# A cross-attention kernel: the last key chunk's three products in two mixing matmuls of 256 columns, its rows laid out by GpSimd, and a shorter norm

**Profiler page.** One profiled execution on the slowest core, in us unless ns is written; L12 is line 12 of the kernel. 1 busy time (PEld: TensorE's weight loads), 2 busy tenths in 40 slices (PEclk: granted clock), 3 DMA queues, 4 the chain that ended last, 5 costly groups with the idle time before them and its releaser, 6 DMA issues.

```text
span 304.5 us, 7366 instructions
## 1 busy us (share of the span) xinstructions
PE 296.4 (97%) x1924; PEld 270.4 (89%) x1924; DVE 218.6 (72%) x574; ACT 249.2 (82%) x1227; POOL 215.4 (71%) x331
## 2 busy tenths in 40 slices
PE   7999999999999999999999999999999999999992
PEld 8999898999999988999999998999999989999982
DVE  3777897776666996666666976666668976666684
ACT  4999798988887798888887788899885987878770
POOL 1678733988887547888885777988885576666754
PEclk9999999999999999999999999999999999999999
DMA  7950000111111011111111101111111111111000
GB/s 213 343 176 3 3 0 24 58 43 52 53 52 41 29 55 55 54 52 52 53 52 52 53 22 54 50 38 49 52 52 54 53 53 54 52 51 31 25 31 34
DMA packets 18764, 17.67 MB, mean 58 GB/s; under 512 B 1840, under 2 KB 18736, under 8 KB 18736
## 3 DMA queue, kind: packets, MB, share of 16 engines
q1 hardware_dynamic: 18736, 17.36, 18.6%
HBM read 13.16 MB, written 4.19 MB: 57 GB/s over the span
## 4 chain that ended last, share of the span: by engine, by line
PE 91%; ACT 3%; DVE 2%; issue 1%; POOL 1%; POOLq 0%; DVEq 0%
PE o_bank L419 35%; PE s_bank L388 33%; PE t_bank L407 11%; PE s_bank L299 2%; PE t_bank L299 2%; PE s_bank L305 1%; PE t_bank L328 1%; PE t_bank L375 1%; ACT probs L510 1%; PE o_bank L299 1%; ACT vo_all L494 1%; PE s_bank L328 1%; PE o_bank L375 1%; DVE neg_max L721 1%; PE o_bank L328 1%
## 5 line engine op out<-in xcount | busy, mean ns | idle before, releaser
L510 ACT ACTIVATE probs<-s_bank,neg_max 128x77 f32<-128x77 f32 x512 | 160.1, 348 | 40.6 <-DVE neg_max L721 40.4
L896 POOL TENSOR_TENSOR probs<-probs,inv_sum 128x462 f32<-128x462 f32 (+1 forms) x94 | 85.6, 923 | 54.5 <-DVE inv_sum L726 54.5
L388 PE MATMUL s_bank<-a_room,xt 128*128 128x462 f32 (+1 forms) x576 | 121.1, 355 | 0.0
L510 ACT ACTIVATION_READ_ACCUMULATOR probs<-s_bank,neg_max 128x1 f32 x512 | 116.9, 228 | 0.0
L419 PE MATMUL o_bank<-vo_room,pt 128*128 128x256 f32 (+1 forms) x640 | 115.9, 335 | 0.1
L419 PEld LDWEIGHTS o_bank<-vo_room,pt 128*128 128x128 f32 x640 | 101.3, 188 | 15.0 <-ACT pt L518 0.5
L388 PEld LDWEIGHTS s_bank<-a_room,xt 128*128 128x128 f32 x576 | 94.7, 189 | 5.8 <-issue 0.2
L721 DVE TENSOR_REDUCE neg_max<-s_bank 128x6 f32<-128x462 f32 (+1 forms) x96 | 55.4, 577 | 12.6 <-PE s_bank L388 12.0
L726 DVE RECIPROCAL inv_sum<-exp_sum 128x6 f32<-128x6 f32 (+1 forms) x96 | 17.4, 181 | 52.6 <-ACT probs L510 52.6
L659 DVE TENSOR_TENSOR pt<-t_bank,pt 128x512 fp32r<-128x512 f32 (+1 forms) x96 | 51.6, 593 | 0.0
L518 ACT ACTIVATE pt<-t_bank 128x512 fp32r<-128x512 f32 (+1 forms) x96 | 44.1, 547 | 1.1 <-PE t_bank L407 1.1
(11 more groups left out here) (95 smaller groups left out, 252.0 us busy)
## 6 DMA issues: line engine op xcount, KB each, us to landing
xt_raw<-in_x_t_dram SPq DMA_DIRECT2D x32, 128.0 KB, 2.0
x_res<-in_x_dram SPq DMA_DIRECT2D x32, 128.0 KB, 2.0
out_dram<-o_tile SPq DMA_DIRECT2D x32, 128.0 KB, 1.7
raw_k<-in_L_xattn_W_K_dram SPq DMA_DIRECT2D x4, 256.0 KB, 4.7
raw_q<-in_W_Q_t_dram SPq DMA_DIRECT2D x4, 256.0 KB, 6.3
raw_v<-in_L_xattn_W_V_dram SPq DMA_DIRECT2D x4, 256.0 KB, 6.8
raw_o<-in_L_xattn_W_O_dram SPq DMA_DIRECT2D x4, 256.0 KB, 7.3
ctx_raw<-in_ctx_t_dram SPq DMA_DIRECT2D x1, 308.0 KB, 3.1
```

Of the source, the lines that this page charges most:

```text
L388: last = nc.tensor.matmul(s_bank[s][:, 0:hi - lo], xt[par][:, st, c, :], a_rows[:, bass.ds(a_slot(b, mv) * ND + c, 1), lo:hi].rearrange("p ...
L510: last = nc.scalar.activation(probs[par][:, h * LK:(h + 1) * LK], s_bank[s][:, (h - h0) * LK:(h - h0 + 1) * LK], ACT.Exp, bias=neg_max[:, ...
L896: nc.gpsimd.tensor_tensor(view, view, inv_sum[:, par, h0:h1].unsqueeze(2).to_broadcast([P, h1 - h0, LK]), ALU.mult).then_inc(scaled, 1)
```

**Old kernel.**

| | before |
|---|---|
| time, median of 3 (lowest to highest) | 306.42 us (305.94 to 309.0) |
| profiled execution: its time / its span | 306.46 us / 304.5 us |
| TensorE busy, granted clock | 296.4 us (97%), 0.998 |
| ScalarE / VectorE / GpSimd busy | 249.2 / 218.6 / 215.4 us |
| chain that ended last: TensorE's share | 91% (o_bank L419 35%, s_bank L388 33%, t_bank L407 11%) |
| all of TensorE's idle time by releaser | 1.5 us at the start, 0.4 us for probs L896, 0.3 us issue |
| GpSimd, mean of one: L896 (probs) / L916 (128x256) / L904 (rstd) | 923 / 740 / 554 ns |
| GpSimd, mean of one 128x1 operation, L902 and L910 | 188 and 187 ns |

**Reference program.**

```python
Qh = (Q @ W_Q).reshape(B, Lq, H, D_K).transpose(0, 2, 1, 3)
Kh = (K @ W_K).reshape(B, Lk, H, D_K).transpose(0, 2, 1, 3)
Vh = (V @ W_V).reshape(B, Lk, H, D_V).transpose(0, 2, 1, 3)
scores = jnp.einsum('bhqd,bhkd->bhqk', Qh, Kh) / jnp.sqrt(jnp.float32(D_K))
attn = jax.nn.softmax(scores + mask, axis=-1)            # mask: -1e9 above the diagonal
ctx = jnp.einsum('bhqk,bhkd->bhqd', attn, Vh)
x = Q + ctx.transpose(0, 2, 1, 3).reshape(B, Lq, H * D_V) @ W_O
mu = jnp.mean(x, axis=-1, keepdims=True)
var = jnp.mean(jnp.square(x - mu), axis=-1, keepdims=True)
out = (x - mu) * jax.lax.rsqrt(var + 1e-5) * ln_gamma + ln_beta      # float32 throughout
```

**Modification.** The last chunk's 80 rows leave 48 of 128 partitions unused. The change fills them: the weights' upper part repeats rows, so that one matmul of 256 columns does two of the three products for some rows, and two such matmuls do all three. For this, 48 columns of the probabilities are repeated (`padded`) ahead of the last transpose, for every tile; the last bank's scaling on GpSimd is cut in two operations (head 15, then heads 10 to 14); VectorE splits the last bank's low part in three operations; and once for each batch GpSimd writes the last chunk's moving rows in three operations (`rest_rows_first`, `rest_rows_second`), on which the first mixing of the batch waits. The norm on GpSimd loses the negated mean and the addition of epsilon; the latter goes to VectorE. In the very first step VectorE takes the third bank's maximum earlier.

```diff
@@ TensorE, mix @@
+                        rest = c == NC - 1
...
+                        if after_vo is not None and rest:
+                            pe.wait_ge(rest_first if s == HI else rest_second, after_vo // NV + 1)
+                        if rest:
+                            moving = rest_slot(s)
+                        else:
+                            moving = vo_wide[:, c, 0:2 * D if s == HI else D]
-                        last = nc.tensor.matmul(o_bank[par][:, 0:wide], pt[par][:, s, c, :], vo_wide[:, c, 0:wide],
+                        last = nc.tensor.matmul(o_bank[par][:, 0:moving.shape[-1]], pt[par][:, s, c, :], moving,
                                                 start=(s == HI and c == 0), stop=(s == LO and c == NC - 1))
@@ TensorE, turn @@
+                    if j == NT - 1:
+                        pe.wait_ge(padded, n + 1)
@@ VectorE @@
-            def turned_lo(n, par):
-                for j in range(NT):
+            def turned_lo(n, par, banks=range(NT)):
+                for j in banks:
                     dve.wait_ge(pt_hi, NT * n + j + 1)
+                    if j == NT - 1:
+                        c = NC - 2
+                        minus_hi(pt[par][:, LO, c, :], t_bank[j][:, 0:P], pt[par][:, HI, c, :])
+                        low = P - BLOCK
+                        minus_hi(pt[par][0:low, LO, c + 1, :], t_bank[j][0:low, P:2 * P], pt[par][0:low, HI, c + 1, :])
+                        nc.vector.tensor_copy(pt[par][low:, LO, c + 1, :], pt[par][0:BLOCK, HI, c + 1, :]).then_inc(pt_lo, 1)
+                        return
...
                 nc.vector.bn_aggr(mean_var[:, par, :], bn_raw[:, par, :]).then_inc(stats_done, 1)
+                dve.wait_ge(stats_done, n + 1)
+                nc.vector.tensor_scalar(var_eps[:, par, :], mean_var[:, par, 1:2], LN_EPS, None, ALU.add).then_inc(ln_small, 1)
...
+                if scores_first:
+                    turned_lo(n, par, range(1))
+                    max_bank(n + 1, 1 - par, 2)
+                    turned_lo(n, par, range(1, NT))
@@ GpSimd @@
+            def scale_heads(par, h0, h1):
+
+                view = probs[par][:, h0 * LK:h1 * LK].rearrange("p (h k) -> p h k", k=LK)
+                return nc.gpsimd.tensor_tensor(view, view, inv_sum[:, par, h0:h1].unsqueeze(2).to_broadcast([P, h1 - h0, LK]), ALU.mult)
...
+                if s < NS - 1:
+                    scale_heads(par, h0, h1).then_inc(scaled, 1)
+                    return
+                scale_heads(par, H - 1, H).then_inc(scaled_end, 1)
+                scale_heads(par, h0, H - 1).then_inc(scaled, 1)
+                pool.wait_ge(scaled_end, n + 1)
+                once, again = doubled(probs[par])
+                nc.gpsimd.tensor_tensor(again, once, ones[:, 0:1].to_broadcast([P, TWICE]), ALU.mult).then_inc(padded, 1)
+
+            def rest_rows_first(b):
+
+                pool.wait_ge(padded, T * b + 1)
+                pool.wait_ge(vo_lo, NV * (b + 1))
+                low = rest_slot(HI)[0:BLOCK].bitcast(F32)
+                nc.gpsimd.tensor_tensor(rest_slot(LO)[P - BLOCK:], low, ones[0:BLOCK].to_broadcast([BLOCK, D]),
+                                        ALU.mult).then_inc(rest_moved, 1)
+                pool.wait_ge(rest_moved, b + 1)
+                high = rest_slot(LO)[0:REST].bitcast(F32)
+                nc.gpsimd.tensor_tensor(rest_slot(HI)[0:REST], high, ones[0:REST].to_broadcast([REST, D]),
+                                        ALU.mult).then_inc(rest_first, 1)
+                pool.wait_ge(rest_first, b + 1)
+
+            def rest_rows_second(b):
+
+                pool.wait_ge(rest_set, 3)
+                edge = rest_slot(LO)[2 * BLOCK:P - BLOCK]
+                nc.gpsimd.tensor_tensor(edge, edge.bitcast(F32), in_rest[2 * BLOCK:P - BLOCK].to_broadcast([BLOCK, D]),
+                                        ALU.mult).then_inc(rest_second, 1)
+                pool.wait_ge(rest_second, b + 1)
...
-                nc.gpsimd.tensor_tensor(var_eps[:], mean_var[:, par, 1:2], eps[:], ALU.add).then_inc(ln_small, 1)
...
-                nc.gpsimd.tensor_tensor(neg_mean[:], mean_var[:, par, 0:1], minus_one[:], ALU.mult)
...
-                nc.gpsimd.tensor_scalar(z[:], y[par][:], neg_mean[:], rstd[:], ALU.add, ALU.mult).then_inc(ln_z, 1)
+                nc.gpsimd.tensor_scalar(z[:], y[par][:], mean_var[:, par, 0:1], rstd[:], ALU.subtract, ALU.mult).then_inc(ln_z, 1)
@@ GpSimd, order @@
-            for n in range(2):
-                for s in range(NS):
-                    scale_bank(n, n, s)
+            for s in range(NS):
+                scale_bank(0, 0, s)
+            rest_rows_first(0)
+            scale_bank(1, 1, 0)
+            pool.wait_ge(scaled, NS + 1)
+            rest_rows_second(0)
+            for s in range(1, NS):
+                scale_bank(1, 1, s)
...
                 step(4 * b + 3, 1)
+                rest_rows_first(b + 1)
+                rest_rows_second(b + 1)
                 step(4 * b + 4, 0)
```

More of the change, by code:

```diff
@@ L45, in build @@
     HKP = NC * P
+    REST = HK - (NC - 1) * P
+    TWICE = P - REST
+    BLOCK = 32
+    assert TWICE == REST - BLOCK and P - BLOCK >= REST and 2 * BLOCK < REST < 3 * BLOCK
     KB = B * LK
@@ L131, in build @@
         minus_half = sb("minus_half", [P, 1], F32)
-        minus_one = sb("minus_one", [P, 1], F32)
-        eps = sb("eps", [P, 1], F32)
+        ones = sb("ones", [P, 1], F32)
+        in_rest = sb("in_rest", [P, 1], F32)
         neg_max = sb("neg_max", [P, 2, H], F32)
@@ L138, in build @@
         mean_var = sb("mean_var", [P, 2, 2], F32)
-        neg_mean = sb("neg_mean", [P, 1], F32)
-        var_eps = sb("var_eps", [P, 1], F32)
+        var_eps = sb("var_eps", [P, 2, 1], F32)
         rstd = sb("rstd", [P, 1], F32)
@@ L151, in build @@
         out_sent = [sem(f"out_sent{i}") for i in range(2)]
-        zeroed, consts = sem("zeroed"), sem("consts")
+        consts, rest_set = sem("consts"), sem("rest_set")
         ctx_hi, ctx_hi_dve, ctx_lo = sem("ctx_hi"), sem("ctx_hi_dve"), sem("ctx_lo")
@@ L162, in build @@
         vo_made, vo_hi, vo_hi_dve, vo_lo = (sem(n) for n in ("vo_made", "vo_hi", "vo_hi_dve", "vo_lo"))
+        vo_padded, rest_moved, rest_first, rest_second = (sem(n) for n in ("vo_padded", "rest_moved", "rest_first", "rest_second"))
+        scaled_end, padded = sem("scaled_end"), sem("padded")
         masked = sem("masked")
@@ L216, in key_chunk, with doubled, rest_slot, last_slots @@
             return rows[:, c * P:(c + 1) * P]
+        def doubled(rows):
+            return rows[..., HK - TWICE:HK], rows[..., HK:HKP]
+        def rest_slot(s):
+            return vo[:, s, NC - 1, :]
+        def last_slots(s):
+            four = vo_room[:, 2 * (NC - 2) * D:].rearrange("p (k n) -> p k n", n=D)
+            return four[:, 0:4:3, :] if s == HI else four[:, 1:3, :]
         def a_slot(b, part):
@@ L372, in vo_banks @@
                     for c in (2 * g, 2 * g + 1):
+                        if first and c == NC - 1:
+                            pe.wait_ge(vo_padded, 1)
                         for dc in range(ND):
@@ L412, in mix @@
                 for s, done in ((HI, pt_hi), (LO, pt_lo)):
-                    wide = 2 * D if s == HI else D
                     for c in range(NC):
+                        rest = c == NC - 1
                         if c % 4 == 0:
@@ L528, in vo_bank_hi @@
                 act.wait_ge(vo_made, NV * b + g + 1)
-                nc.scalar.activation(vo[:, HI, 2 * g:2 * g + 2, :], vo_bank[g][:].rearrange("p (c n) -> p c n", c=2),
-                                     ACT.Copy).then_inc(vo_hi, 1)
+                out = last_slots(HI) if g == NV - 1 else vo[:, HI, 2 * g:2 * g + 2, :]
+                nc.scalar.activation(out, vo_bank[g][:].rearrange("p (c n) -> p c n", c=2), ACT.Copy).then_inc(vo_hi, 1)
             def batch(b, last):
@@ L654, in _ @@
         def _(dve):
-            nc.vector.memset(probs[0][:, HK:HKP], 0.0)
-            nc.vector.memset(probs[1][:, HK:HKP], 0.0).then_inc(zeroed, 1)
             def minus_hi(out_lo, value, hi):
@@ L744, in statistics @@
             def statistics(n, par):
-                dve.wait_ge(zeroed, 1)
+                dve.wait_ge(consts, 4)
                 dve.wait_ge(bn_done, n + 1)
                 nc.vector.bn_aggr(mean_var[:, par, :], bn_raw[:, par, :]).then_inc(stats_done, 1)
+                dve.wait_ge(stats_done, n + 1)
+                nc.vector.tensor_scalar(var_eps[:, par, :], mean_var[:, par, 1:2], LN_EPS, None, ALU.add).then_inc(ln_small, 1)
             def last_scale(n, par, s):
@@ L756, in last_scale @@
                                         ALU.mult).then_inc(scaled_dve, 1)
+                if s == NS - 1:
+                    dve.wait_ge(scaled_dve, NS - 1)
+                    once, again = doubled(probs[par])
+                    nc.vector.tensor_copy(again, once).then_inc(padded, 1)
             def last_norm(n, half, par):
@@ L783, in vo_low, with step @@
```

(53 more changed lines are left out.)

**Estimate beforehand.** The prediction took TensorE, busy for 97% of the span, to bound the kernel. Saved mixing columns (-3.4 us) and three changes of batch (+3.3 us) summed to about nothing: 306.2 us, range 303.2 to 308.6.

**After the run.** New time over old: 1.0439, so slower.

| | before | after |
|---|---|---|
| time, median of six runs (lowest to highest) | 306.33 us (305.85 to 309.0) | 319.87 us (318.6 to 321.9) |
| ratio to before, 95% interval | | 1.0439 (1.0412 to 1.0467): slower |
| profiled execution: its time / its span | 306.46 / 304.5 us | 321.9 / 320.0 us |
| six ordinary tiles of the first batch, from mixing to mixing | 47.46 us, 7.91 each | 49.22 us, 8.20 each |
| two tiles at the first change of batch | 18.21 us | 21.85 us |

A forecast was written before the change was run, and what follows sets the result against it.

The forecast's parts named there:

- its terms, -3.4 and +3.3 us: Whole kernel: 3.4 us saved by fewer mixing columns, 3.3 us lost at three changes of batch; sum about nothing.
- A tile loses 256 mixing columns: TensorE's mixing, every tile: 256 of 7,680 columns go; 3.7 to 3.9 us over 32 tiles, counted as 3.4 us.
- No wait in an ordinary tile: Ordinary tile: GpSimd's 0.8 us free takes some 0.6 us of split scaling and padding, so TensorE does not wait.
- the prediction's slower case: GpSimd's row operations take 0.9 us each, VectorE's low parts delay every tile by 0.1 us: 310 us, chance 0.14.
- The norm gives back 2 x 0.19 us: GpSimd's norm, every tile: returns 2 x 0.19 us against the added split scaling and padding.
- Three operations of GpSimd at a change of batch: GpSimd between `vo` low parts and scaling: up to 0.74 us each; changes of batch cost about 1.1 us each.
- TensorE had no slack there: Change of batch: TensorE's weight loads waited 0.24 us between transposes, so scaling arriving 1.2 us later or more delays it.
- The changes of batch as a whole: Three changes of batch at about 1.1 us each: 3.3 us lost in all.

**Why the prediction was wrong.**

The prediction said 306.2 us, within 303.2 to 308.6, with a chance of 0.14 for slower by over 1%; its terms, -3.4 and +3.3 us, give 306.3. It was 319.87 us against 306.33, a ratio of 1.0439 (1.0412 to 1.0467).

The main cause is that the change put work on two engines whose rounds end only tenths of a us ahead of TensorE's, while it shortened TensorE's round by 0.1 us. VectorE's round for one tile (reciprocal of bank 2, the third bank of scores, then maxima, residual, statistics, low parts, maximum of bank 2, ScalarE's exponentials, reciprocal) went from 7.21 to 8.04 us without idle time, against 7.91 us that TensorE needed for a tile before: of the 0.8 us some 0.5 is the last low part in three operations, 0.2 epsilon. Idle time that the profile puts down to no engine comes on top in some rounds, up to 0.35 us: two rounds in a row took 8.37 and 8.04 us, and an ordinary tile 8.20. GpSimd's chain from the first scaling to the last grew by z, from 0.56 to 1.23 us, and lost two operations of 0.19 us. With z adding the negated mean again and the low part in one operation, the kernel took 308.48 us; with z's edit alone 318.24, with the low part's alone 314.88. So neither alone explains the loss; together they are 11.4 of 13.5 us, and the larger part is VectorE's: 9.8 us once z is fast, 5.0 while it is slow.

Point by point:

- A tile loses 256 mixing columns, worth 3.4 us in all: right, a little too large. Where TensorE bounded the tiles again, an ordinary tile took 7.82 us instead of 7.91, 0.09 us less, 2.8 us over 32 tiles.
- No wait in an ordinary tile, since GpSimd has 0.8 us free: this step failed, and it is the one that matters. It followed GpSimd alone. The time from maximum to reciprocal on VectorE was never added up, though the operations added to it were in the diff; it had at most 0.7 us to spare and got 0.8. The price was 0.2 to 0.3 us in an ordinary tile, and more than that at the changes of batch. In the prediction's slower case VectorE's low parts did stand, but with 0.1 us a tile and no row behind it, and the 310 us of that case lay outside the stated range.
- The norm gives back 2 x 0.19 us on GpSimd: failed. The two small operations went, but z by subtraction takes 1.23 us where z by addition took 0.56, so the norm grew by 0.3 us a tile. With the norm part of the change alone (z subtracting, and epsilon on VectorE) the kernel took 310.48 us, ratio 1.0127 (1.0105 to 1.0149). The prediction counted nothing for z, although its form had changed.
- Three operations of GpSimd at a change of batch cost 1.1 us each time: right in mechanism and size, measured apart. They took 0.61, 0.61 and 0.66 us, where up to 0.74 was allowed. Left out, they brought 308.48 down to 306.05 us, and two tiles there from 19.6 to 18.5 to 18.7 us. That TensorE had no slack there was read from a weight load that waited 0.24 us, which the profile puts down to issue and not to GpSimd.
- The changes of batch as a whole were far too small in the sum. In the profiled execution the three cost 9.8 us and not 3.3: 4.3 us stay with z adding and the low part in one operation, about 2.5 us are the lower clock (an estimate), and the other 3.0 us are what the slow z and the longer low parts cost there.
- Not foreseen: after TensorE stood still for 1.25 and 0.40 us at a change of batch, it was granted 0.57 of its clock over the next 4 us, and six score matmuls took 2.66 instead of 1.50 us. After the same waits at the second change the clock stayed full.

The clock is not the main cause. The mean granted clock in the six executions of the changed kernel ran from 0.985 (321.9 us) to 0.998 (318.8 us), and the fastest took 318.6 us at 0.997, 12.3 us above the kernel before. So about 1 us of the 13.5 is the clock's, an estimate from these executions.

What stays open: it was not tried whether GpSimd's split scaling and padding alone cost anything; with VectorE and z mended, ordinary tiles went at TensorE's pace with them in place. And 306.05 us without the rows is 0.3 us under the kernel before, where 2.8 us of saved columns were to be seen: the changes of batch still took 0.3 to 0.5 us more each there, the ordinary tiles behind them gave back 0.7 us of their gain, and why was not traced.

**What to carry to other kernels.**

In a pipeline whose main engine is 97% busy, add up the closed round of every other engine (its queue, with what it waits for in the middle) before work is moved to it: VectorE was 72% busy and had at most 0.7 us of a 7.9 us tile to spare. When an operation changes its form, its old duration is no estimate; fewer instructions may take longer. Two chains that end close together have to be mended together: each edit alone showed 1.6 and 5.0 us, both 11.4 us.

**What the runs showed of the hardware.**

- GpSimd's tensor_scalar of 128x256 float32 took 559 to 584 ns as add then multiply (five kernels), and 1,226 to 1,229 ns as subtract then multiply (three kernels); 1,245 ns where the mean was first copied to a tile of its own, so the place of the operand is not what made it slow.
- Fewer partitions saved no time on GpSimd: multiplying 32x256 elements took 608 ns and 80x256 took 611 ns. On VectorE the subtractions of 128x128 and 96x128 took 278 and 277 ns and a copy of 32x128 took 271 ns, against 415 ns for the subtraction of 128x256 in one.
- The Trainium skill, "GPSIMD Engine Reference", 3.1, puts a two-input elementwise operation at about half of VectorE's speed. The trace agrees roughly: 746 ns on GpSimd for 128x256 (z times gamma) and 424 ns on VectorE (the second addition to y, which reads one input from the matmul's bank).
- TensorE's granted clock was 0.57 over 4 us after a stretch in which it waited 1.25 and 0.40 us and was busy for 2.35 of 4.00 us. After the same two waits at the next change of batch it stayed at 1.00, and in six executions of the changed kernel its mean lay between 0.985 and 0.998.
